# Layer 0 of a cross network: one fp32 matmul in place of three fp32r passes

## The edit

All blocks now take the path that blocks 0, 1, 2, 8 and 9 had: one fp32 matmul a slice on `z` and `w0`. `z_hi`, `z_lo`, `w0_hi`, `w0_lo` and what makes them are gone, with the waits on them; the places of all other work are as before.

```diff
-SPLIT = [b for b in range(3, NB) if len(BLOCKS[b]) > 1]
...
-DVE_Z, DVE_LO, DVE_M0, DVE_SUMS = (0, 0.5, 1.5), (2.5, 3.5, 4.5), 8, 8.5
+DVE_Z, DVE_M0, DVE_SUMS = (0, 0.5, 1.5), 8, 8.5
...
-                        for p in range(NP):
-                            if b + 1 in SPLIT and n == place(b, ACT_HI[p]):
-                                z_high(b + 1, p)
...
-                if b > SPLIT[0]:
-                    dve.wait_ge(s_z_lo, NP * sum(x < b for x in SPLIT))
...
-                        for p in range(NP):
-                            if b + 1 in SPLIT and n == place(b, DVE_LO[p]):
-                                z_low(b + 1, p)
...
-                if b not in SPLIT:
-                    pe.wait_ge(s_z, NP * b + p + 1)
-                else:
...
-                    pe.wait_ge(s_z_hi, NP * SPLIT.index(b) + p + 1)
-                    pe.wait_ge(s_z_lo, NP * SPLIT.index(b) + p + 1)
+                pe.wait_ge(s_z, NP * b + p + 1)
                 for k in range(*PARTS[p]):
...
-                    if b not in SPLIT:
-                        last = nc.tensor.matmul(to, w0[0:n, k], z[0:n, k, 0:w], start=first, stop=end)
-                    else:
-                        nc.tensor.matmul(to, w0_hi[0:n, k], z_hi[0:n, k, 0:w], start=first, stop=False)
-                        nc.tensor.matmul(to, w0_hi[0:n, k], z_lo[0:n, k, 0:w], start=False, stop=False)
-                        last = nc.tensor.matmul(to, w0_lo[0:n, k], z_hi[0:n, k, 0:w], start=False, stop=end)
+                    last = nc.tensor.matmul(m0_ps[:, 0:w], w0[0:KR, k], z[0:KR, k, 0:w],
+                                            start=(k == 0), stop=(k == L0 - 1))
```

More of the change, by code:

```diff
@@ L157 @@
 PE_TURN, PE_G, PE_L0 = 1, 9.5, (5, 6, 8)
-DVE_Z, DVE_LO, DVE_M0, DVE_SUMS = (0, 0.5, 1.5), (2.5, 3.5, 4.5), 8, 8.5
+DVE_Z, DVE_M0, DVE_SUMS = (0, 0.5, 1.5), 8, 8.5
 POOL_JOIN = 0
-ACT_COLS, ACT_HI, ACT_M0, ACT_G = 1, (1.5, 2.5, 3.5), 7.5, (9.5, 9.5)
+ACT_COLS, ACT_M0, ACT_G = 1, 7.5, (9.5, 9.5)
 FIRST_TURN, FIRST_M0, FIRST_DIAG = 3, (7, 8), 6
@@ L188, in cin_tower @@
         w0 = sb("w0", [P, L0, M])
-        w0_hi = sb("w0_hi", [P, L0, M], F32R)
-        w0_lo = sb("w0_lo", [P, L0, M], F32R)
         w1_hi = sb("w1_hi", [P, F, M], F32R)
@@ L209, in cin_tower @@
         z = sb("z", [P, L0, WIDEST])
-        z_hi = sb("z_hi", [P, L0, WIDEST], F32R)
-        z_lo = sb("z_lo", [P, L0, WIDEST], F32R)
         m0_hi = sb("m0_hi", [P, 2, WIDEST], F32R)
@@ L250, in cin_tower @@
         s_w0 = sem("s_w0")
-        s_w0_hi = sem("s_w0_hi")
-        s_w0_lo = sem("s_w0_lo")
         s_w1_hi = sem("s_w1_hi")
@@ L259, in cin_tower @@
         s_z = sem("s_z")
-        s_z_hi = sem("s_z_hi")
-        s_z_lo = sem("s_z_lo")
         s_l0 = sem("s_l0")
@@ L458, in move_cols @@
                 copy(x_cols[:, c0:c0 + n, :], m0_ps[:, 0:F * n].rearrange("p (c f) -> p c f", f=F)).then_inc(s_cols, 1)
-            def z_high(b, p):
-                k0, k1 = PARTS[p]
-                act.wait_ge(s_z, NP * b + p + 1)
-                if b > SPLIT[0]:
-                    act.wait_ge(s_l0, b)
-                copy(z_hi[0:KR, k0:k1, 0:width(b)], z[0:KR, k0:k1, 0:width(b)]).then_inc(s_z_hi, 1)
             def m0_high(b):
@@ L534, in _ @@
             move_cols(0)
-            act.wait_ge(s_w0, 1)
-            copy(w0_hi[0:KR], w0[0:KR]).then_inc(s_w0_hi, 1)
             m0_high(0)
@@ L588, in products @@
                     x_rot[0:n, b % 2, L0:L0 + 1, 0:w].broadcast_to([n, k1 - k0, w]), ALU.mult).then_inc(s_z, 1)
[L590 to L596, removed]
             def m0_low(b):
@@ L680, in _ @@
                 products(0, p)
-            dve.wait_ge(s_w0_hi, 1)
-            nc.vector.tensor_tensor(w0_lo[0:KR], w0[0:KR], w0_hi[0:KR].bitcast(F32), ALU.subtract)\
-                .then_inc(s_w0_lo, 1)
             m0_low(0)
@@ L742, in layer0 @@
                     pe.wait_ge(s_w0, 1)
-                if b not in SPLIT:
-                    pe.wait_ge(s_z, NP * b + p + 1)
-                else:
-                    if p == 0 and b == SPLIT[0]:
-                        pe.wait_ge(s_w0_hi, 1)
-                        pe.wait_ge(s_w0_lo, 1)
-                    pe.wait_ge(s_z_hi, NP * SPLIT.index(b) + p + 1)
-                    pe.wait_ge(s_z_lo, NP * SPLIT.index(b) + p + 1)
-                for k in range(*PARTS[p]):
-                    n, first, end = KR, k == 0, k == L0 - 1
-                    to = m0_ps[:, 0:w]
-                    if b not in SPLIT:
-                        last = nc.tensor.matmul(to, w0[0:n, k], z[0:n, k, 0:w], start=first, stop=end)
-                    else:
-                        nc.tensor.matmul(to, w0_hi[0:n, k], z_hi[0:n, k, 0:w], start=first, stop=False)
-                        nc.tensor.matmul(to, w0_hi[0:n, k], z_lo[0:n, k, 0:w], start=False, stop=False)
-                        last = nc.tensor.matmul(to, w0_lo[0:n, k], z_hi[0:n, k, 0:w], start=False, stop=end)
+                pe.wait_ge(s_z, NP * b + p + 1)
+                for k in range(*PARTS[p]):
+                    last = nc.tensor.matmul(m0_ps[:, 0:w], w0[0:KR, k], z[0:KR, k, 0:w],
+                                            start=(k == 0), stop=(k == L0 - 1))
                 if p == NP - 1:
```

## The computation

```python
e = jnp.stack([tbl_0[ids[:, 0]], ..., tbl_38[ids[:, 38]]], axis=1)     # (1024, 39, 16)
x0 = xk = e
for W in (f0, f1, f2):                                                 # 39*39 or 128*39 rows, 128 columns
    z = jnp.einsum('bfd,bgd->bfgd', x0, xk).reshape(b, f * g, d)
    cur = jnp.einsum('bpd,pm->bmd', z, W)
    outs.append(cur)
    xk = cur
z = jnp.sum(jnp.concatenate(outs, axis=1), axis=-1)
h = jnp.concatenate([z, dense_ctx], axis=1)
h = jnp.maximum(h @ W_top1 + b_top1, 0.0)
h = jnp.maximum(h @ W_top2 + b_top2, 0.0)
y = h @ W_top3
```

## The kernel as it stood

| | before |
|---|---|
| median of 3 runs (range) | 210.37 us (209.68 to 212.44) |
| profiled execution, slowest core: span | 210.9 us |
| spans of the 8 cores | 204.2 to 210.9 us |
| TensorE matmul busy | 179.2 us (85%) |
| VectorE busy | 154.4 us (73%) |
| ScalarE busy | 131.7 us (62%) |
| GpSimd busy | 150.6 us (71%) |
| `z_hi` on ScalarE, x15 | 10.9 us |
| `z_lo` on VectorE, x15 | 14.7 us |
| layer 0 in fp32r, L758 to L760, x105 | 10.6 + 10.2 + 10.2 us |
| layer 0 in fp32, L756, x70 | 13.0 us |

### Profiler output for the unedited kernel

How to read it: one execution, slowest core, us unless ns; L and a number is a source line. 1 busy time by engine, 2 the same in 40 slices (tenths; PEclk the granted TensorE clock), 3 DMA queues, 4 the chain that set the end, 5 groups by cost and what they waited for, 6 DMA issues and landing times.

```text
span 210.9 us, 3198 instructions; the slowest of 8 cores (204.2 to 210.9 us)
## 1 busy us (share of the span) xinstructions
PE 179.2 (85%) x881; PEld 141.4 (67%) x881; DVE 154.4 (73%) x385; ACT 131.7 (62%) x446; POOL 150.6 (71%) x128
## 2 busy tenths in 40 slices
PE   0180988599579999996999699869999999999996
PEld 0030866486448878873887388649778878867994
DVE  0054448496499999999999999996898898980002
ACT  0160459247684897898689768863897898860002
POOL 0778679996884799999999999899698298350000
PEclk9998599889999999999999999976999999995799
DMA  5696783947939304921472163311200000000000
GB/s 120 186 176 135 161 160 87 274 68 159 241 30 225 67 8 85 245 48 10 130 169 23 8 153 51 92 22 42 58 3 2 0 0 5 2 0 0 3 0 0
DMA packets 35112, 17.11 MB, mean 81 GB/s; under 512 B 22761, under 2 KB 33302, under 8 KB 35094
## 3 DMA queue, kind: packets, MB, share of 16 engines
q1 hardware_dynamic: 32895, 14.52, 31.4%
q10 hardware_dynamic: 855, 2.07, 3.5%
q0 software_dynamic: 1344, 0.32, 2.8%
HBM read 15.62 MB, written 1.28 MB: 80 GB/s over the span
## 4 chain that ended last, share of the span: by engine, by line
PE 51%; DVE 18%; DMA 15%; SPq 10%; issue 4%; DVEq 0%; POOL 0%
PE u_ps L779 11%; PE u_ps L780 10%; PE u_ps L783 10%; DVE z L586 8%; DVE acc_v L624 7%; DMA x_block<-emb 6%; SPq L334 6%; PE g_ps_low L808 5%; DMA x_rot<-x_block 5%; PE m_ps L758 2%; DMA emb<-in_tables,at_row 2%; DMA ids<-in_ids 2%; PE m_ps L760 2%; PE m_ps L759 2%; PE u_ps L813 2%
## 5 line engine op out<-in xcount | busy, mean ns | idle before, releaser
L453 ACT ACTIVATE prod<-u_ps,x_cols 128x128 f32<-128x128 f32 x300 | 85.5, 385 | 24.2 <-PE u_ps L783 21.2
L624 DVE SCALAR_TENSOR_TENSOR acc_v<-u_ps,x_cols,acc_v 128x128 f32<-128x128 f32 x284 | 78.5, 339 | 7.5 <-issue 7.1
L400 POOL TENSOR_TENSOR acc_p<-acc_p,prod 128x512 f32<-128x512 f32 (+1 forms) x50 | 66.4, 1329 | 15.8 <-ACT prod L453 11.1
L779 PE MATMUL u_ps<-w_hi,m_hi 128*128 128x512 f32 (+1 forms) x160 | 67.8, 424 | 6.7 <-DVE acc_v L624 6.7
L780 PE MATMUL u_ps<-w_lo,m_hi 128*128 128x512 f32 (+1 forms) x160 | 64.0, 400 | 0.0
L783 PE MATMUL u_ps<-w_hi,m_lo 128*128 128x512 f32 (+1 forms) x160 | 63.9, 399 | 0.0
L377 POOL DMA_INDIRECT emb<-in_tables,at_row x42 | 49.3, 1174 | 8.7 <-issue 5.0
L586 DVE TENSOR_TENSOR z<-x_rot 120x768 f32<-120x768 f32 (+3 forms) x30 | 36.7, 1249 | 12.8 <-DMA x_rot<-x_block 12.4
L779 PEld LDWEIGHTS u_ps<-w_hi,m_hi 128*128 128x128 f32 x160 | 31.0, 194 | 17.1 <-DVE acc_v L624 10.9
L783 PEld LDWEIGHTS u_ps<-w_hi,m_lo 128*128 128x128 f32 x160 | 31.0, 194 | 6.7
L780 PEld LDWEIGHTS u_ps<-w_lo,m_hi 128*128 128x128 f32 x160 | 31.1, 194 | 4.7
(11 more groups left out here) (66 smaller groups left out, 187.4 us busy)
## 6 DMA issues: line engine op xcount, KB each, us to landing
x_rot<-x_block SPq DMA_DIRECT2D x6, 480.0 KB, 8.5
x_rot<-x_block SPq DMA_DIRECT2D x6, 360.0 KB
w<-in_w SPq DMA_DIRECT2D x4, 512.0 KB
g<-in_w ACTq DMA_DIRECT2D x3, 512.0 KB
x_rot<-x_block SPq DMA_DIRECT2D x4, 240.0 KB, 3.7
x_block<-emb SPq DMA_DIRECT2D x24, 32.0 KB, 7.4
wt<-in_wt SPq DMA_DIRECT2D x1, 768.0 KB
x_rot<-x_block SPq DMA_DIRECT2D x4, 180.0 KB
```

What stands on the lines that cost most here:

```text
L400: nc.gpsimd.tensor_tensor(acc_p[:, slot, 0:n], before, prod[:, POOLED.index(u) % PR, 0:n], ALU.add)\
L453: return nc.scalar.activation(dst, src, ACT.Copy, **kw)
L624: nc.vector.scalar_tensor_tensor(acc, u_ps[:, i % UR, M * f:M * (f + 1)], x_cols[:, c, FU * g + f:FU * g + f + 1], acc, ALU.mult, ALU.add)\
L779: nc.tensor.matmul(bank, m_hi, w_hi, start=True, stop=False)
```

## Timing with the edit

Faster: a run takes 3.5% less time than it did.

| | before | after |
|---|---|---|
| median (range) | 212.44 us (209.68 to 216.75) of 5 | 204.97 us (202.62 to 224.48) of 5 |
| ratio, 95% interval | | 0.9654 (0.9553 to 0.9754) |
| profiled execution: time, span of the slowest core | span 210.9 us | 204.28 us, span 202.5 us |
| spans of the 8 cores | 204.2 to 210.9 us | 196.1 to 202.5 us |

What follows compares the result with a forecast made beforehand. TensorE was taken to set the pace in the five middle blocks. Fp32 +3.2, stalls -1.5, first low-part wait -1.1 gave +0.6 us, less about 1.5 us for the clock: 209.5 us, range 205 to 213 us.

Steps and rivals of the forecast that it cites:

- Where the change acts: Only the five blocks between about 57 us and 153 us, where TensorE sets the pace, can move.
- What the freed VectorE time is worth: The change takes 14.7 us from VectorE, nearly 3 us a block; this buys mostly idle time by the middle of a block.
- That the stalls would stay: TensorE's stalls at the heads of three later blocks come from the large products and shrink only 0.5 us each, 1.5 us in all.
- The rival: VectorE's lag at a block's head sums the whole block's work; stalls vanish with the clock's fall, giving 204 us; no own chance.
- the 6.7 us of stalls: Rival's term: the stalls at the heads of blocks vanish, and 6.7 us come off.
- The 3.5 us of the clock: Rival's term: the granted clock's fall to 0.83 in the last of the three later blocks vanishes, and 3.5 us come off.
- The price of the fp32 matmul: On TensorE, fp32 instead of fp32r costs 0.5 to 0.8 us a block, 2.5 to 4 us for five blocks.

Runs made afterwards that it cites:

- three fp32r passes: Changed kernel with three fp32r matmuls a slice in blocks 3 to 7 on rounded w0 and products, high and low parts left out; 202.87 us, ratio to before 0.9635.
- narrow additions: Kernel before, each GpSimd addition after a chunk's first taking one of the four fields, low parts still made; 199.47 us, ratio to before 0.9433.

## Afterwards

### Why the prediction came near in time and was wrong in its reason

Forecast were 209.5 us, a range of 205 to 213 us, and most likely a change within 2%; measured were 204.97 us, at the low edge of that range, and 3.5% less than before, an outcome that had been given a chance of 0.23. That the time lies as near as it does is luck, the width of the range and not the argument: the forecast let the stalls shrink by 1.5 us in all, and they all but vanished.

The main cause of the outcome: VectorE's subtractions for the low parts read both inputs from SBUF, as its products and its final sums of a chunk do, and such work and GpSimd's additions lengthen each other. With the subtractions gone, VectorE's instructions with two SBUF inputs took 6.1 us of a block instead of 10.9 us (a pair of large products 1.8 us instead of 4.7 us), GpSimd's unchanged work took 17.1 us instead of 18.9 us, and in three blocks TensorE no longer waited for VectorE. With the subtractions alone put back into the changed kernel it took 210.12 us, 0.9958 of before, and a block 20.2 us instead of 18.4 us. With other VectorE work of nearly the same length, which reads PSUM, in their place it took 204.06 us and a block stayed at 18.4 to 18.5 us.

- **Where the change acts: right.** Only the blocks in the middle moved. Three of them gave 1.8 to 2.2 us each, where the clock was full in both kernels; the block before them and those after them moved by at most 0.4 us on the cores compared.
- **What the freed VectorE time is worth: right in itself.** The prediction said that it would buy mostly idle time. In the changed kernel VectorE stands idle for 2.6 us of a block of 18.36 us, and filling those 2.6 us with work that reads PSUM changed nothing.
- **That the stalls would stay: wrong, and this is the step that failed.** The prediction reasoned that the stalls stand at the head of a block, behind two products of 4.7 us; the products stay at their place; so the stalls stay, less 0.5 us each. It took the 4.7 us as a property of the products. Another row of the same kernel showed the same pair in 1.8 us, which asked for an explanation: what ran on GpSimd at that moment. In the slow pair it was two additions, in the fast one a gather. In the changed kernel the pair took 1.8 us in each of four blocks, and TensorE's waits for VectorE over them fell from 6.3 to 0.2 us.
- **It was not one unlucky meeting either.** With one gather of GpSimd moved in the kernel before, the pair fell to 2.9 us, yet the block stayed at 20.1 us, since VectorE's final sums and subtractions then met the additions. The changed kernel has such a meeting as well: its final sums take 2.6 us of a block instead of 0.7 us, and TensorE hardly waits. With the same gather moved in the changed kernel, the pair rose from 1.8 to 2.9 us and the block from 18.4 to 19.5 us. What counts, as far as these runs show, is how much two-input SBUF work VectorE and GpSimd do beside each other, and where in the block it falls.
- **The rival's time was right and its reason was not.** The strongest way to the other side was put at 204 us, by a VectorE that is overloaded over the whole block. Load alone was shown not to matter, by the work from PSUM that filled VectorE again and cost nothing. Of its terms, the 6.7 us of stalls came true (6.3 to 0.2 us). The 3.5 us of the clock held for two of the eight cores, and there it was 2.3 us: the fourth of these blocks took 23.17 us before, where the granted clock fell to 0.85 of full over the block after a wait of 1.83 us, 20.9 us on the six cores that kept the full clock after the same wait, and 18.75 us after.
- **The price of the fp32 matmul: right in sign, too large.** 0.5 to 0.8 us a block was forecast, in five blocks. Where TensorE had no waits a block took 17.77 us with fp32 against 17.42 to 17.61 us with the three passes on seven of the eight cores, 0.2 to 0.4 us. In the three later blocks it cost nothing: with three fp32r passes and no parts they took 18.4 to 18.7 us, as with fp32.

The Trainium skill, "SBUF — State Buffer", section "Who interferes with whom", states that a VectorE instruction with two SBUF inputs contends with a GpSimd instruction that reads SBUF, and that one with at most one SBUF input, outside the two-port performance modes, does not. The traces agree: the products (both inputs in SBUF) took 4.7 us beside additions and 1.8 us beside a gather, and the weighing, VectorE's multiply-and-add with one input in PSUM and one in SBUF, took the same 0.34 us in the mean in all eight kernels.

What stays open: what sets the 18.4 us that are left. TensorE's work fits in 17.6 us with three passes. GpSimd's sequence is the strongest candidate: its busy time of 17.1 us and some 1.3 us between its instructions fill the block in the changed kernel, as 18.9 and 1.3 us filled it before, and in the first two of the three blocks it never paused for more than 0.2 us at once, before, after, with three fp32r passes, with the subtractions back, or with the added PSUM work. If it does set the pace, then the 1.8 us that a block gained are the 1.8 us by which GpSimd's unchanged work became shorter. But no run shortened that sequence without shortening the collisions as well: narrow additions brought the block to 17.6 us and did both.

### What to carry to other kernels

When one line shows two durations for the same shape, find what ran on the other engines at both moments before taking either as its price. Busy time that an instruction removes is not its worth: ask also what it stretches, and count VectorE's instructions with two SBUF inputs apart from those that read PSUM where GpSimd computes at the same time. And a mark that each block has once, read from block to block on every core, settled here to 0.1 us what medians spread over 7 us could not.

### What the runs showed of the hardware

- Two 120x768 products on VectorE took 4.7 us beside two 128x512 additions on GpSimd, and the additions 3.29 us. A product beside a gather took 0.94 us and most additions 1.29 us, 4.5 us for the four one after another; that the engines took turns is read from this sum and not seen directly.
- A gather issued by GpSimd left the products at 1.81 us for the pair, but was itself longer: 1.68 us beside them, 0.96 us for the one before it.
- A slice of layer 0, 256 columns wide, kept TensorE for about 0.43 us in fp32 (three slices and the matmul behind them took 1.53 us from start to start, 0.23 us of it that matmul), and for 0.35 us in three fp32r passes (0.12 us from one to the next), at full clock.
